# Four edits in an eight-stage transformer kernel: token-major end, output copies, quantised entry, first FFN

## The edit

Four places are edited. In `token_tail`, the outputs are turned and joined half by half, the first up product goes ahead of the second half's turns, the rounding of tile t-1 goes ahead of the peak of tile t, and turn, down product and output come one tile later. In `turned_attention`, the copy of the output bank goes ahead of the first exponential of a step. At the quantised attention's entry, one normalisation with `twice=True` takes the place of two: the logarithm gets scale 1 + eps and bias eps squared. There ScalarE scales the inputs, VectorE does all the rounding, and GpSimd has no work. In the first FFN, activations and hidden rows are split in three bfloat16 parts, and rounded weights are written as bfloat16; three matmuls take the place of one in float32.

```diff
 def layer_norm(...):
                 if weight is not None:
                     dve.wait_ge(normed, NH)
+                    dve.wait_ge(loaded, 16 * len(loads))
...
+                    if twice:
+                        nc.scalar.activation(rstd[:, cols], g.bank[2 + n][:], ACT.Ln, scale=1.0 + LN_EPS,
+                                             bias=g.eps_squared[:, 0:1]).then_inc(log_done, 1)
...
 def turned_attention(...):   # scalar
             for n in range(STEPS):
                 for s in range(2 * GROUP):
-                    if LEAD <= n < GROUPS + LEAD:
-                        f, half = (n - LEAD) * GROUP + s // 2, s % 2
-                        i = 2 * f + half
-                        act.wait_ge(turned_ready, i + 1)
-                        if n >= LEAD + 2 and s == 0:
-                            act.wait_ge(out_ready, n - LEAD - 1)
-                        nc.scalar.activation(probs_t[...], half_bank(i), ACT.Exp).then_inc(probs_ready, 1)
                     if s == 0 and n >= LEAD + 2:
                         m = n - LEAD - 2
                         act.wait_ge(out_ready, m + 1)
                         if m >= 2:
                             act.wait_ge(out_turned, m - 1)
                         nc.scalar.copy(out_t[:, m % 2, :], out_bank[:, 0:S]).then_inc(out_copied, 1)
+                    if LEAD <= n < GROUPS + LEAD:
+                        f, half = (n - LEAD) * GROUP + s // 2, s % 2
+                        i = 2 * f + half
+                        act.wait_ge(turned_ready, i + 1)
+                        nc.scalar.activation(probs_t[...], half_bank(i), ACT.Exp).then_inc(probs_ready, 1)
...
 def fp8_ffn(nc, g):
+        x_split = Splitter(nc, mem, "f0_x_split", [(g.xn[...], [x_parts[:, r, ...] for r in range(3)], None)
+            for n in range(NH) for c in range(DC)], x_rest, 2)
...
                 round_next(0)
+                x_split.subtract(dve, nc.vector)
                 round_next(1)
...
             def _(act):
+                x_split.scalar(act)
...
+                        nc.scalar.copy(hid_parts[:, 0, m, ...], hid[:, (i - 1) % 4, :]).then_inc(h_first, 1)
...
+                        nc.scalar.copy(hid_parts[:, 1, m, ...], hid_rest[:, (i - 2) % RESTS, :]).then_inc(h_second, 1)
+            @block.gpsimd
+            def _(pool):
...
+                        nc.gpsimd.tensor_tensor(hid_rest[:, i % RESTS, :], hid[:, i % 4, :],
+                                                hid_parts[:, 0, m, ...], ALU.subtract).then_inc(h_rest, 1)
...
+                        nc.gpsimd.tensor_tensor(hid_parts[:, 2, m, cols], hid_rest[:, (i - 1) % RESTS, :],
+                                                hid_parts[:, 1, m, cols], ALU.subtract).then_inc(h_third, 1)
             def _(pe):
...
-                            last = nc.tensor.matmul(g.bank[2 * (i % 2) + j][:], wt[:, c, m * P:(m + 1) * P],
-                                                    g.xn[:, c, n * HALF:(n + 1) * HALF], ...)
+                            for r in range(3):
+                                last = nc.tensor.matmul(g.bank[2 * (i % 2) + j], wt[:, c, m * P:(m + 1) * P],
+                                                        x_parts[:, r, c, n * HALF:(n + 1) * HALF], ...)
...
-                pe.wait_ge(h_done, len(groups))
...
+                        if i < NH:
+                            pe.wait_ge(h_third, NH * m + n + 1)
+                        for r in range(3):
+                            last = nc.tensor.matmul(g.bank[4 + i], down[...], hid_parts[:, r, m, ...], ...)
...
 def quantized_attention(nc, g):
-            layer_norm(nc, g, "ln_a2", g.x, g.xn, loads=[...])
-            layer_norm(nc, g, "qa_ln2", g.xn, g.xn, weight=ln[:, 0, :], bias=ln[:, 1, :], loads=[...])
+            layer_norm(nc, g, "ln_a2", g.x, g.xn, weight=ln[:, 0, :], bias=ln[:, 1, :], twice=True, loads=[...])
...
+                    for n, s in enumerate((K, V, Q, QX)):
+                        lows, grids = low[:, n % 2], grid[:, n % 2]
+                        dve.wait_ge(low_made, DC * (n + 1))
+                        fp8_grid(nc, steps, lows, grids)
+                        steps.do(v.tensor_tensor(wide[:], lows, grids, ALU.add))
+                        v.tensor_tensor(xq[:, s] if s != QX else g.xn[:], wide[:], grids, ALU.subtract).then_inc(rounded, 1)
+                        dve.wait_ge(rounded, n + 1)
+                    dve.wait_ge(more_in, 48)
...
-                @block.gpsimd
-                def _(pool):
-                    steps = Steps(pool, pool_rounded)
...
+                @block.scalar
+                def _(act):
+                    act.wait_ge(recip_made, 1)
+                    for n, s in enumerate((K, V, Q, QX)):
+                        if n >= 2:
+                            act.wait_ge(rounded, n - 1)
+                        for c in range(DC):
+                            nc.scalar.mul(low[:, n % 2, c], g.xn[:, c], in_recip[:, s, c:c + 1]).then_inc(low_made, 1)
...
 def token_tail(...):   # tensor
-                for j in range(PAIRS):
-                    turn_o(j)
-                for j in range(PAIRS):
-                    join(j)
-                for t in range(NT):
+                for hn in range(NH):
+                    turn_o(2 * hn)
+                    turn_o(2 * hn + 1)
+                    join(2 * hn)
+                    join(2 * hn + 1)
+                for t in range(HT):
                     turn_x(t)
                 up(0)
-                for t in range(NT + 1):
+                for t in range(HT, NT):
+                    turn_x(t)
+                for t in range(NT + 2):
                     if t + 1 < NT:
                         up(t + 1)
-                    if t < NT:
-                        turn_h(t)
-                    if t >= 1:
-                        down(t - 1)
+                    if 1 <= t <= NT:
+                        turn_h(t - 1)
+                    if t >= 2:
+                        down(t - 2)
...
                         v.tensor_tensor(h..., g.psum[:, 6:8, :], silu..., ALU.mult).then_inc(h_done, 1)
+                    if 1 <= i <= NT:
+                        t = i - 1
+                        dve.wait_ge(h_shifted, t + 1)
...
+                        v.tensor_scalar(hq[:, t % 2, :], hid[:, t % 3, :], ROUND, 127.0, ...).then_inc(h_rounded, 1)
...
+                    if i < NT:
...
                         steps.do(v.tensor_reduce(peak[:, t:t + 1], h, AX.X, ALU.max, apply_absolute_value=True))
...
-                    if i >= 2:
-                        t = i - 2
+                    if i >= 3:
+                        t = i - 3
                         dve.wait_ge(down_done, t + 1)
```

More of the change, by code:

```diff
@@ L104, in _ @@
             steps.do(nc.gpsimd.memset(g.eps[:], LN_EPS))
+            steps.do(nc.gpsimd.memset(g.eps_squared[:], LN_EPS * LN_EPS))
 def layer_norm(nc, g, name, src, dst, weight=None, bias=None, loads=(), scratch=None,
-               before=None, between=None, beside=None, more=None):
+               before=None, between=None, beside=None, more=None, twice=False):
     with ExitStack() as stack:
@@ L666, in channel_attention, with fp8_round @@
         turned_attention(nc, g, mem, "ca", heads, values, finish, added=added, first=rows, loads_after=rows.loads_after)
-def fp8_round(nc, steps, w, tmp):
+def fp8_round(nc, steps, w, tmp, out):
     steps.do(nc.vector.tensor_scalar(tmp.bitcast(I32), w.bitcast(I32), 0x7F800000, None, ALU.bitwise_and))
@@ L676, in fp8_round @@
     steps.do(nc.vector.tensor_tensor(w, w, tmp, ALU.add))
-    steps.do(nc.vector.tensor_tensor(w, w, tmp, ALU.subtract))
+    steps.do(nc.vector.tensor_tensor(out, w, tmp, ALU.subtract))
 def fp8_ffn(nc, g):
@@ L683, in fp8_ffn @@
     FC = F // P
+    RESTS = 2
     with ExitStack() as stack:
@@ L690, in fp8_ffn @@
                    + [(scales[:], g.dram["f0_scales"])])
+        x_parts = mem.sbuf("f0_x_parts", [P, 3, DC, T], BF16)
+        x_rest = mem.sbuf("f0_x_rest", [P, 2, HALF])
         silu = mem.sbuf("f0_silu", [P, 2, HALF])
-        hid = mem.sbuf("f0_hid", [P, FC, T])
+        hid = mem.sbuf("f0_hid", [P, 4, HALF])
+        hid_rest = mem.sbuf("f0_hid_rest", [P, RESTS, HALF])
+        hid_parts = mem.sbuf("f0_hid_parts", [P, 3, FC, T], BF16)
         wq = mem.sem("f0_rounded")
         g_done, silu_done, h_done, y_done, x_done = (mem.sem("f0_" + s) for s in ("gate_up", "silu", "hid", "y", "xadd"))
-        gate = w[:, 0, :].rearrange("p (c o) -> p c o", c=DC)
-        up = w[:, 1, :].rearrange("p (c o) -> p c o", c=DC)
-        down = w[:, 2, :].rearrange("p (c o) -> p c o", c=FC)
+        h_first, h_second, h_rest, h_third = (mem.sem("f0_h" + s) for s in ("first", "second", "rest", "third"))
+        x_split = Splitter(nc, mem, "f0_x_split", [
+            (g.xn[:, c, n * HALF:(n + 1) * HALF], [x_parts[:, r, c, n * HALF:(n + 1) * HALF] for r in range(3)], None)
+            for n in range(NH) for c in range(DC)], x_rest, 2)
```

(101 more changed lines are left out.)

37 lines of the change are left out of this document (14 added, 23 removed).

## The computation

```python
def _L0_ffn_ref(x, ...):                      # first FFN
    gate = silu(x @ fp8(gate_w) * gate_scale)
    up = x @ fp8(up_w) * up_scale
    return (gate * up) @ fp8(down_w) * down_scale
def _L2_xattn_ref(hidden_states, cond, ...):  # quantised attention
    ln_out = _ln(hidden_states, ln_w, ln_b)   # hidden_states is already _layernorm(x)
    q = fp8_linear(ln_out, wq, wq_scale, q_in_scale)    # and k, v, qx, each with its own in_scale
    ...
def _div_clamp_fp8(x, scale):
    y = clip(x / scale, -448, 448).astype(bfloat16)
    return y.astype(float8_e4m3fn).astype(float32)
def _L3_ffn_ref(x, ...):                      # the token-major end: bit_linear rounds to 8 bits by token
    gate = silu(bit_linear(x, gate_w, gate_b))
    val = bit_linear(x, val_w, val_b)
    return bit_linear(gate * val, out_w, out_b)
x = x + _L0_xattn_ref(_layernorm(x), ctx)     # stage a0; f0, a1, f1, a2, f2, a3, f3 follow
```

## The kernel as it stood

| what | value |
|---|---|
| time, median of 3 runs | 2342.24 us (2337.85 to 2347.18) |
| profiled execution, its own time | 2345.95 us |
| its span | 2344.1 us |
| mean granted TensorE clock | 0.924 |
| PE, TensorE matmul busy | 1964.9 us (84%) |
| DVE, VectorE busy | 1117.2 us (48%) |
| ACT, ScalarE busy | 994.8 us (42%) |
| POOL, GpSimd busy | 584.0 us (25%) |

### Profiler output for the unedited kernel

The page is one execution under the profiler, slowest core; times in us unless marked ns, Lnnn a source line. Parts: engine busy times, 40 slices in busy tenths (PEclk is TensorE's granted clock), DMA queues, the critical chain, the costliest instruction groups (busy, mean ns, idle before and its releaser), DMA issues. The chain is left out here.

```text
span 2344.1 us, 27737 instructions
## 1 busy us (share of the span) xinstructions
PE 1964.9 (84%) x9748; PEld 1131.0 (48%) x9748; DVE 1117.2 (48%) x2178; ACT 994.8 (42%) x2092; POOL 584.0 (25%) x655
## 2 busy tenths in 40 slices
PE   2888678979926899998999999999799997569865
PEld 0433336734413485485447754577445665234342
DVE  6745226823275494493246622466210321647554
ACT  1662025512125774673836637366221121316643
POOL 4410018300022533242512212022220151431010
PEclk9999888988977999999999999999898998779978
DMA  7610321010020000101000000000215231253000
GB/s 222 192 59 37 90 93 38 6 68 0 0 108 1 1 1 1 54 1 55 0 1 1 1 1 0 1 1 1 92 36 193 95 129 43 101 161 74 22 3 16
DMA packets 46789, 117.19 MB, mean 50 GB/s; under 512 B 8588, under 2 KB 27801, under 8 KB 40726
## 3 DMA queue, kind: packets, MB, share of 16 engines
q1 hardware_dynamic: 43580, 106.54, 13.5%
q0 software_dynamic: 3072, 8.87, 1.2%
HBM read 84.74 MB, written 30.51 MB: 49 GB/s over the span
## 5 line engine op out<-in xcount | busy, mean ns | idle before, releaser
L2445 PEld LDWEIGHTS bank<-qa_cross_probs_t,qa_vx 128*128 128x128 f32 x1024 | 123.9, 191 | 85.0 <-ACT qa_cross_probs_t L2072 85.0
L2064 ACT ACTIVATE qa_cross_probs<-bank,qa_cross_neg_max 128x512 f32<-128x512 f32 x128 | 88.0, 688 | 157.2 <-DVE qa_cross_neg_max L2033 157.0
L2445 PE MATMUL bank<-qa_cross_probs_t,qa_vx 128*128 128x128 f32 x1024 | 145.7, 285 | 4.8 <-ACT qa_cross_probs_t L2072 4.8
L2439 PE MATMUL bank<-qa_kx,qa_qx 128*128 128x512 f32 x256 | 130.5, 594 | 3.2 <-PEq L49 3.2
L2033 DVE TENSOR_REDUCE qa_cross_neg_max<-bank 128x1 f32<-128x512 f32 x128 | 88.6, 692 | 88.5 <-PE bank L2439 88.5
L2217 POOL TENSOR_TENSOR qa_cross_shifted<-qa_cross_low,qa_cross_grid 128x512 f32<-128x512 bf16 x32 | 36.8, 1151 | 278.8 <-DVE qa_cross_grid L2210 278.8
L389 DVE TENSOR_REDUCE ca_neg_max<-bank 128x2 f32<-128x1024 f32 x64 | 77.4, 1221 | 41.5 <-PE bank L313 31.8
L389 DVE TENSOR_REDUCE ia_neg_max<-bank 128x2 f32<-128x1024 f32 x64 | 77.4, 1221 | 31.2 <-PE bank L313 31.0
L1825 ACT ACTIVATE f_hid<-bank,f_b 128x320 f32<-128x320 f32 x64 | 33.7, 527 | 131.2 <-PE bank L1775 131.2
L1786 PE MATMUL bank<-f_w,f_hid 128*128 128x256 f32 (+1 forms) x384 | 88.9, 384 | 0.5 <-ACT f_hid L1825 0.5
L407 ACT ACTIVATE ca_probs_t<-bank 128x512 f32<-128x512 f32 x128 | 72.8, 598 | 34.1 <-PE bank L339 33.2
(11 more groups left out here) (530 smaller groups left out, 4461.6 us busy)
## 6 DMA issues: line engine op xcount, KB each, us to landing
f_w<-in_f_w SPq DMA_DIRECT2D x21, 1024.0 KB, 7.2
ca_k<-k_scratch SPq DMA_DIRECT2D x8, 768.0 KB, 5.6
ia_k<-k_scratch SPq DMA_DIRECT2D x8, 768.0 KB, 5.7
f_w<-in_f_w SPq DMA_DIRECT2D x1, 3840.0 KB, 12.0
k_scratch<-ca_k_parts SPq DMA_DIRECT2D x4, 768.0 KB, 3.7
ca_q<-q_scratch SPq DMA_DIRECT2D x8, 384.0 KB, 6.7
key_windows<-la_rows SPq DMA_DIRECT2D x12, 256.0 KB, 3.7
k_scratch<-ia_k_parts SPq DMA_DIRECT2D x4, 768.0 KB, 3.7
```

The costliest lines, as they stand in the source:

```text
L2064: nc.scalar.activation(probs[:, i % 3, cols], score_bank(i)[:, cols], ACT.Exp, bias=neg_max[:, i % 4, s:s + 1], accum_out=sums[:, i % 4, s ...
L2439: return nc.tensor.matmul(bank[:], qx[:, h, b * S + qt * P:b * S + (qt + 1) * P], kx[:, h // 2, b * SK:(b + 1) * SK], start=True, stop=True)
L2445: last = nc.tensor.matmul(bank[:, kk * P:(kk + 1) * P], vx[:, b * KC + c, h // 2 * HD:(h // 2 + 1) * HD], probs_t[:, c, :], start=(c == 0) ...
```

## On the chip

New time over old: 0.9663, so faster.

The changed kernel takes 2262.37 us (median; 2261.55 to 2267.44) against 2342.24 before: the ratio is 0.9663, with a 95% interval of 0.9639 to 0.9687, so 79.9 us less. The profiled execution of after spans 2259.5 us, at a mean granted TensorE clock of 0.931.

The account below looks back on a forecast made before the run. Each edit was taken to act where one engine waits for another, so each was summed by itself: 30, 22, 13 and 11 us, together 76 off 2342, stated as 2267 us, range 2249 to 2289.

Parts of the forecast that it names:

- The end: Window over six token tiles, about 10.2 us per tile: rounding earlier and turning one tile later leaves about 5.4, some 30 us less.
- The quantised entry: Window 654 to 718: second normalisation goes, scalings move to ScalarE, GpSimd drops out; four VectorE rounds of 6.8 us, 22 less.
- The attentions: TensorE waits 0.39 us per step for the output copy; with the copy first, 32 steps give about 13 us less.
- The first FFN: Three bfloat16 parts replace each float32 product, 62 us become 46; splitting and engine interference take back 5: 11 us less.
- The rival: FFN subtractions on GpSimd stretch VectorE's roundings, costing some 60 us; the end's loop stays bound; 2367 us; slower given 0.02.

## Looking back

### Why the prediction was right

The kernel was forecast to fall from 2342 to 2267 us and took 2262.4. The main cause is the loop of the end, in which TensorE now turns and multiplies each token tile's hidden rows one tile later: with that loop changed alone, the kernel before took 2310.5 us against 2345.5 on the same chip, 35 us less. The entry of the quantised attention gave 24.9 us, the output copies in the two attentions 13.2 and the first FFN 3.3.

- **The end, forecast 30 us less, measured 36.0.** The mechanism was right: TensorE stood idle 4.45 us per tile for a rounding, with the next up products queued behind. The pace was mis-sized: VectorE's 4.6 us of work with gaps was put at 5.4 us per tile, and 4.53 came in the last three periods, because the gaps nearly vanished (VectorE was busy 29.08 us of 30.30). With the waits gone the granted clock of the loop rose from 0.79 to 1.00. No run parted off what that rise was worth by itself; an estimate from the rows is 1.5 us of the 5.7 saved per tile, because a tile's up and down products took 4.01 and 1.48 us before and 2.93 and 1.04 after.
- **Of the two moves in the end, one was enough.** The forecast credited two together, the rounding put ahead of the next tile's peak on VectorE and the turn one tile later on TensorE. With the rounding put back behind the peak the kernel took 2265.0 us, and seven periods of the loop 30.5 us against 30.3 with both moves. With the turn put back it took 2278.0 us, and the seven periods 44.1 against 64.9 before. So the later turn is enough by itself; the order on VectorE helps only where the turn is early. Before, one chain set the period: the next tile's up products, SiLU, hidden product and peak, then this tile's rounding and turn, the down product, and only then the following up products. One tile of slack on TensorE opens that circle.
- **The quantised entry, forecast 22 us less, measured 24.9.** The round of VectorE was forecast at 6.8 us and took 6.84 (652.70 to 659.54). With the second normalisation put back into the changed kernel the entry took 58.7 us instead of 45.4, so 13.3 us are the normalisation's, where about 12 were forecast; the rest, 11.6, came with GpSimd out of the stage, beside which VectorE's instructions had been stretched by 15.2 us, and the scalings on ScalarE.
- **The attentions, forecast 13 us less, measured 13.2**, 6.6 in each from the first output copy to the last. A wait of 0.39 us in each of 32 steps was summed; the trace of before has 27 waits of products for a copy, 12.8 us in all, and the one of after two, 1.2 us. The sum held because the copy lay between two groups of products on TensorE's own path.
- **The first FFN, forecast 11 us less, measured 3.3: this is the step that failed.** The saving in TensorE's instructions was read rightly: a float32 product issues twice at 0.43 us, three bfloat16 parts cost 0.64, and 62 us should become 46. The failed term is what splitting and the shared work of GpSimd and VectorE would take back: 5 us were forecast, about 12.7 came (16 less 3.3). With GpSimd's subtractions cut to 8 of 512 columns the stage took 68.3 us instead of 80.1. Of these 11.8 us, 7.3 lie in the gate and up products, where GpSimd stretches VectorE's roundings; 2.9 in the down products, where TensorE waits for GpSimd's last subtractions themselves; and 1.6 ahead of any subtraction, at another granted clock. Splitting the input put the first gate and up product 19.3 us behind the stage's start, where it stood 15.7 before: 3.6 us more. A 9.10 us pair of VectorE instructions beside GpSimd in the quantised entry had shown the stretching before the change; it was not summed for the FFN by the number of roundings that GpSimd's 24 subtractions would meet. They met 12 of 32, at 0.8 to 1.0 us each, about 10 us of VectorE's time.
- **That the total came so near is in part luck.** The end and the entry gave 9 us more than forecast and the FFN 8 less. The terms forecast, 76 us, leave 2266 rather than the 2267 stated. The two profiled executions differ by a further 7.2 us in stretches that no summed term covers (84.6 less 77.4); repeated runs of the kernel before spread over 9 us, so no cause is claimed for it.

The rival, that GpSimd's subtractions would stretch VectorE's roundings and make the kernel slower, had the right mechanism and the wrong size: some 60 us were put down for it in the stage, and 7.3 came.

The Trainium skill, "SBUF — State Buffer", section "Who interferes with whom", says that GpSimd shares a pair of ports with VectorE, held for a whole instruction, and that VectorE contends with it when an instruction has two SBUF inputs or runs in a two-port mode. The trace agrees in this stage: a rounding with two SBUF inputs took 1.52 us beside a subtraction and 0.69 without, and the hidden product, which reads PSUM and one SBUF tile, took its usual 0.75 us at 211.89 while GpSimd subtracted.

The same skill, "FP8 and Floating Point Precision", section "TensorE Precision Notes", says that float32 takes four passes through the array. The trace agrees: two instructions of 0.43 us for one float32 product are 0.86, four times the 0.21 of a bfloat16 one.

### What to carry to other kernels

When an engine's order makes it wait for a result of the tile it has only just fed, put its later steps off by one tile before tuning any instruction, and look at which engine's busy time then fills the period. When work is moved to GpSimd, count the instructions on VectorE, from SBUF to SBUF, that will run beside it, and charge each what such an instruction costs in a trace at hand: here 0.8 to 1.0 us beside a subtraction of 1.15, and 3.7 us and more beside GpSimd instructions of over 4 us in the quantised entry. Then look for the engine that waits for the last of the moved work. A recurring wait of a few tenths of a microsecond on the bounding engine can be summed by its count.

### What the runs showed of the hardware that was not expected

GpSimd and VectorE stretch each other. GpSimd's subtraction of 512 float32 columns took 1.15 us at least and up to 1.86 beside the roundings, and VectorE's rounding instruction on 512 columns went from 0.43 us alone to 1.26. In the FFN, TensorE's busy time fell by 13.7 us (74.33 to 60.66), yet the stage became only 3.3 us shorter; with GpSimd's subtractions cut to 8 of 512 columns it was 15.1 us shorter (83.4 to 68.3).
